# Attention over all keys, first layer: scores and exponentials issued by pairs of key tiles

**Profiler page.** One profiled execution on the slowest core, in us unless ns is written; L12 is line 12 of the kernel. 1 busy time (PEld: TensorE's weight loads), 2 busy tenths in 40 slices (PEclk: granted clock), 3 DMA queues, 4 the chain that ended last, 5 costly groups with the idle time before them and its releaser, 6 DMA issues.

```text
span 3859.2 us, 96244 instructions
## 1 busy us (share of the span) xinstructions
PE 3611.5 (94%) x36619; PEld 3190.7 (83%) x36619; DVE 3307.5 (86%) x4543; ACT 1546.6 (40%) x2046; POOL 677.4 (18%) x572
## 2 busy tenths in 40 slices
PE   4999999999999999999799999999999999999997
PEld 3777777777777777777699999999999999999997
DVE  5998888888989888889788888888888888878886
ACT  6888777887787778778000000000000000000000
POOL 6022222111222221112210111011110111101110
PEclk8999999999999999999799999999999999999998
DMA  3666666666766666666111111111111111111110
GB/s 93 207 207 195 199 198 200 198 199 197 208 192 200 197 200 198 198 197 189 55 44 47 38 48 48 47 47 39 47 48 47 47 39 53 48 47 34 53 42 28
DMA packets 200267, 445.87 MB, mean 116 GB/s; under 512 B 12048, under 2 KB 28944, under 8 KB 199952
## 3 DMA queue, kind: packets, MB, share of 16 engines
q1 hardware_dynamic: 163712, 340.03, 29.3%
q10 hardware_dynamic: 29184, 79.70, 6.1%
q0 software_dynamic: 7056, 21.08, 2.0%
HBM read 361.01 MB, written 79.76 MB: 114 GB/s over the span
## 4 chain that ended last, share of the span: by engine, by line
PE 67%; DVE 17%; issue 10%; ACT 2%; DMA 2%; POOL 1%; DVEq 1%; SPq 0%; ACTq 0%; POOLq 0%
PE acc L1017 37%; PE acc L999 12%; PE acc L987 11%; DVE p_sb L852 7%; PE maskT L975 4%; DVE p_sb L732 3%; DVE p_sb L749 2%; DVE e_sb L741 2%; DMA adj_sb<-in_adj_dram 1%; DVE es L691 1%; PE aux L1055 1%; DVE oc L863 1%; PE aux L1072 1%; ACT e_sb L591 1%; DVE es L694 0%
## 5 line engine op out<-in xcount | busy, mean ns | idle before, releaser
L1017 PE MATMUL acc<-v,p_sb 128*128 128x129 f32 (+1 forms) x16384 | 1865.3, 276 | 72.5 <-DVE p_sb L852 65.6
L1017 PEld LDWEIGHTS acc<-v,p_sb 128*128 128x128 f32 x16384 | 1847.8, 193 | 87.3 <-DVE p_sb L852 77.5
L852 DVE SCALAR_TENSOR_TENSOR p_sb<-v_raw,xT_hi,m_sb 128x512 f32<-128x512 uint8 (+2 forms) x2048 | 1540.2, 805 | 291.7 <-PE acc L1017 289.0
L999 PEld LDWEIGHTS acc<-v_raw,p_sb 128*128 128x128 f16 x12288 | 789.3, 98 | 311.4 <-issue 65.7
L999 PE MATMUL acc<-v_raw,p_sb 128*128 128x129 f16 (+1 forms) x12288 | 882.0, 220 | 46.8 <-DVE p_sb L732 42.1
L591 ACT ACTIVATE e_sb<-acc,beta_n,beta_s 128x512 f32<-128x512 f32 x1024 | 802.2, 785 | 252.3 <-PE acc L987 250.6
L741 DVE TENSOR_TENSOR e_sb<-e_sb,m_sb 128x1024 f32<-128x1024 f32 x512 | 650.7, 1271 | 184.4 <-ACT e_sb L591 175.6
L732 DVE TENSOR_TENSOR p_sb<-e_sb,p_sb 128x1024 f16<-128x1024 f32 x512 | 657.3, 1284 | 0.0
L587 ACT CAST m_sb<-maskT 128x1024 uint8<-128x1024 bf16 (+1 forms) x512 | 518.6, 1013 | 64.7 <-PE maskT L975 31.1
L975 PE MATMUL maskT<-ident_b,adj_sb 128*128 128x128 bf16 x4096 | 397.8, 220 | 38.0 <-issue 38.0
L987 PE MATMUL acc<-xT_hi 128*128 (+1 forms) x1024 | 391.0, 382 | 1.0 <-ACT e_sb L591 1.0
(11 more groups left out here) (132 smaller groups left out, 1432.5 us busy)
## 6 DMA issues: line engine op xcount, KB each, us to landing
adj_sb<-in_adj_dram SPq DMA_DIRECT2D x256, 1024.0 KB, 5.4
mask_scratch<-m_sb ACTq DMA_DIRECT2D x128, 512.0 KB, 3.1
m_sb<-mask_scratch SPq DMA_DIRECT2D x128, 512.0 KB, 3.3
v_raw<-src_scratch ACTq DMA_DIRECT2D x16, 512.0 KB, 3.5
v<-in_x_dram SPq DMA_DIRECT2D x8, 512.0 KB, 3.7
xb<-in_x_dram POOLq DMA_DIRECT2D x16, 256.0 KB, 6.1
x_scratch<-xb POOLq DMA_DIRECT2D x16, 256.0 KB, 4.0
h_scratch<-hb POOLq DMA_DIRECT2D x16, 256.0 KB, 2.8
```

What stands on the lines that cost most here:

```text
L852: ins = dve.scalar_tensor_tensor(out=p_sb[:, u % PRING, k, :], in0=v0_flat[:, ds((b % 2) * KB + k * BLK, BLK)], scalar=call[:, k, ds(jt, 1 ...
L999: ins = pe.matmul(acc0(t), weights[:, wh, t * P:(t + 1) * P], v0[:, ds((q * UNR + u) * (2 * VP) + vh * VP, VW)], start=(first and t % 2 == ...
L1017: ins = pe.matmul(acc1(k, t), p_sb[:, u % PRING, k, t * P:(t + 1) * P], v1_flat[:, ds(jt * HW + k * VW, VW)], start=(first and t % 2 == 0) ...
```

**Starting point.**

| what | us |
|---|---|
| median of 3 timed runs | 3860.16 (3857.27 to 3860.85) |
| span of the profiled execution, the time that its profile gives | 3859.2 |
| TensorE busy, whole span | 3611.5 (94%) |
| VectorE busy, whole span | 3307.5 (86%) |
| ScalarE busy, whole span | 1546.6 (40%), nearly all in the first layer |
| 700 to 1300 us: TensorE, VectorE, ScalarE, GpSimd busy | 567.20, 530.45, 477.93, 114.78 of 600 |
| 100 to 1750 us: idle of TensorE before the value products | 43.6, of it 39.0 on VectorE's low halves |
| 100 to 1750 us: idle of VectorE before the mask product | 173.6, of it 165.1 on the exponential |

**Reference program.**

```python
def _L0_gnn_ref(x, adj, beta):
    norm2 = jnp.linalg.norm(x, axis=1, keepdims=True)
    cos = beta * (x @ x.T) / (norm2 @ norm2.T + EPS)
    masked = cos + (1.0 - adj) * NEG
    P = jax.nn.softmax(masked, axis=1)
    return P @ x
...
h = jnp.maximum(_layernorm(x, axis=-1), 0.0)
x = x + _L0_gnn_ref(h, adj, L0_gnn_beta)
h = jnp.maximum(_layernorm(x, axis=-1), 0.0)
x = x + _L1_gnn_ref(h, adj, L1_gnn_ff0_w, ...)   # two heads, same adjacency
```

**Patch.** Scores are made for two key tiles in one go, in the two neighbouring banks, behind one wait for the exponential of the pair before; then come both mask transposes of the pair, then the values of two earlier tiles. ScalarE takes one exponential over 1024 columns for a pair. It casts the high half of every second pair (before: of the last of four), behind the next pair's exponential and ahead of that pair's mask copy. The values trail by 6 tiles in place of 7.

```diff
-LAG = (7, 2)
+LAG = (6, 2)
...
             def turn0(b, q, first=False, after=None):
-                for u in range(UNR):
-                    s = b * NT + q * UNR + u
...
-                    pair = b * (NT // 2) + q * (UNR // 2) + u // 2
-                    if u % 2:
-                        act.wait_ge(mask_done, s + 1)
-                        act.copy(mask_pair(q, u // 2), maskT[:, u // 2 % 2, :]).then_inc(mcopy_done, 1)
-                    elif not first:
+                    if not first:
                         act.wait_ge(p_made, pair - EBUF + 1)
-                    act.wait_ge(scores_done, s + 1)
-                    act.activation(e_sb[:, u // 2 % EBUF, (u % 2) * BLK:(u % 2 + 1) * BLK], scores[:, u % 2, :], ACT.Exp,
+                    act.wait_ge(scores_done, pair + 1)
+                    act.activation(e_sb[:, r, :], scores.rearrange("p h n -> p (h n)"), ACT.Exp,
                                    bias=beta_n[:, 0:1], scale=beta_s[:, 0:1]).then_inc(exp_done, 1)
-                    if u == 1 and not is_zero(b, q):
-                        last_high_weights(pair - 1, is_zero(b, q - 1))
-                    if u == LAG[0] - 1 and after:
+                    if r % 2 == 0 and not (first and r == 0):
+                        high_weights(pair - 1, (r - 1) % PRING, first or (is_zero(b, q - 1) and r == 0))
+                    if r == UNR // 2 - 1 and after:
                         after()
+                    act.wait_ge(mask_done, 2 * pair + 2)
+                    act.copy(mask_pair(q, r), maskT[:, r % 2, :]).then_inc(mcopy_done, 1)
...
-                    dve.wait_ge(exp_done, 2 * pair + 2)
+                    dve.wait_ge(exp_done, pair + 1)
                     dve.wait_ge(mcopy_done, pair + 1)
                     dve.tensor_tensor(e, e, mask_pair(q, r), ALU.mult).then_inc(pw_made, 1)
                     if not (first and r == 0):
                         low_weights(pair - 1, r - 1)
-                    if r == UNR // 2 - 1:
+                    if r % 2:
                         continue
...
+            def scores_of(b, q, r):
                 rows = ds(b * BLK, BLK)
...
+                    pe.wait_ge(exp_done, b * (NT // 2) + q * (UNR // 2) + r)
+                for h in range(2):
+                    keys = ds((q * UNR + 2 * r + h) * P, P)
+                    for i, (kk, rr) in enumerate(((xT_hi, xT_hi), (xT_hi, xT_lo), (xT_lo, xT_hi))):
+                        ins = pe.matmul(scores[:, h, :], kk[:, keys], rr[:, rows], start=(i == 0), stop=(i == 2))
                 ins.then_inc(scores_done, 1)
...
-                    if layer == 0:
+                    if layer == 0 and u % 2 == 0:
+                        scores_of(b, q, u // 2)
                         mask_T(b, q, u)
-                        scores_of(b, q, u)
+                        mask_T(b, q, u + 1)
```

More of the change, by code:

```diff
@@ L566, in sums, with high_weights @@
                     act.copy(oc_flat[:, i * 2 * VW:(i + 1) * 2 * VW], acc[:, bank, 0:2 * VW]).then_inc(sums_out, 1)
-            def last_high_weights(pair, first):
+            def high_weights(pair, r, first):
                 act.wait_ge(pw_made, pair + 1)
@@ L572, in last_high_weights @@
                     act.wait_ge(pv_done, 2 * (pair - PRING) + 2)
-                act.copy(p_16[:, PRING - 1, 0, :], e_sb[:, EBUF - 1, :]).then_inc(phi_made, 1)
+                act.copy(p_16[:, r, 0, :], e_sb[:, r, :]).then_inc(phi_made, 1)
             def turn0(b, q, first=False, after=None):
-                for u in range(UNR):
-                    s = b * NT + q * UNR + u
-                    if u == 0 and not first and not (is_zero(b, q - 1)):
+                for r in range(UNR // 2):
+                    pair = b * (NT // 2) + q * (UNR // 2) + r
+                    if r == 0 and not first and not (is_zero(b, q - 1)):
@@ L579, in turn0 @@
                         act.wait_ge(mask_out, (b * NQ + q - 1) * 16)
                         act.wait_ge(pw_made, b * (NT // 2) + (q - 1) * (UNR // 2))
-                    if u == 2 and not is_zero(b, q):
+                    if r == 1 and not is_zero(b, q):
                         act.wait_ge(mcopy_done, b * (NT // 2) + q * (UNR // 2))
                         store_mask(b * NQ + q - 1, q + NQ - 1)
-                    pair = b * (NT // 2) + q * (UNR // 2) + u // 2
-                    if u % 2:
-                        act.wait_ge(mask_done, s + 1)
-                        act.copy(mask_pair(q, u // 2), maskT[:, u // 2 % 2, :]).then_inc(mcopy_done, 1)
-                    elif not first:
+                    if not first:
@@ L624, in _ @@
                             ep0_rows(b, t)
-            last_high_weights(S1 // 2 - 1, False)
+            high_weights(S1 // 2 - 1, PRING - 1, False)
             sums(NB, 0)
@@ L977, in mask_T @@
                 ins.then_inc(mask_done, 1)
-            def scores_of(b, q, u):
-                keys = ds((q * UNR + u) * P, P)
+            def scores_of(b, q, r):
                 rows = ds(b * BLK, BLK)
-                if is_first(b, q) and u < 2:
+                if is_first(b, q) and r == 0:
                     pe.wait_ge(lo_done, 2 * NCH)
                 else:
-                    pe.wait_ge(exp_done, b * NT + q * UNR + u - 1)
-                for i, (kk, rr) in enumerate(((xT_hi, xT_hi), (xT_hi, xT_lo), (xT_lo, xT_hi))):
-                    ins = pe.matmul(scores[:, u % 2, :], kk[:, keys], rr[:, rows], start=(i == 0), stop=(i == 2))
+                    pe.wait_ge(exp_done, b * (NT // 2) + q * (UNR // 2) + r)
[3 more added lines that the diff above has]
+                        ins = pe.matmul(scores[:, h, :], kk[:, keys], rr[:, rows], start=(i == 0), stop=(i == 2))
                 ins.then_inc(scores_done, 1)
```

**Estimate beforehand.** TensorE was taken to bound the first layer at 6.2 us for two pairs; the ring's 6.5 to 6.7 plus statistics and sums' copies gave 6.9 against 6.86, times 256 about 10 us more: 3870 us, range 3805 to 3935.

**Outcome.** Run time went up by 1.1%.

The changed kernel takes 3901.65 us (median of 4 runs, 3896.93 to 3903.17); the kernel before took 3860.51 us beside it (4 runs). The ratio is 1.0108 with a 95% interval of 1.0093 to 1.0122: slower by 1.1%. The span of the profiled execution grew from 3859.2 to 3900.2 us, by 41.0 us, and nearly all of it lies in the first layer: from the first mask product to the last it takes 1785 us where it took 1745.

A forecast was written before the change was run, and what follows sets the result against it.

The forecast's parts named there:

- later copies of the sums: Once per block, sums' copies stand behind a 1024-column exponential while TensorE waits: some 1 to 2 us in each of 16 blocks.
- ring over two pairs: First layer, VectorE and ScalarE: closed chain of waits summing to 6.63 us, taken as 6.5 to 6.7, above TensorE's 6.2.
- VectorE's lighter load: VectorE loses a 0.75 us cast: alone pays little; the other side, shorter waits, at 6.65 us about 3806 us; faster 0.37.
- loop turns, block ends and waits: First layer, kernel before: the 0.6 us above TensorE's pace for two pairs, in which its value products wait for VectorE.
- scores' single buffering: First layer: the scores are no longer double-buffered; named without a size of its own.

The follow-up runs named there:

- all three edits: The changed kernel with the second slot's load held back, the sums' copies ahead of the exponential and the cast behind the mask copy: 3848.52 us, ratio 0.9953.

**Why the prediction was right in direction and short in size.**

The changed kernel is 1.08% slower (interval 0.93 to 1.22%); the prediction had it slower by about 10 us, from a ring of waits between VectorE and ScalarE and from later copies of the sums, with 3901.65 us inside its range of 3805 to 3935. The main cause is one that it didn't name. **At the end of each block TensorE jumps back to the start of its block loop and must wait for code, and the change made that wait longer by moving a data load ahead of it.** The jump took 3.71 us before and 5.07 us after. Held back until the next block's first scores, with nothing else altered, the load lets the jump take 3.74 us and brings the ratio from 1.0108 to 1.0039. Moved forward by 0.7 us in the kernel before, it makes the jump 6.04 us long and that kernel slower by 1.16%. That direction and range held is in part luck: the costs that were named and a saving on VectorE cancel in turns 1 to 6 of a block (a turn is eight key tiles), and 34 of the 41 us lie in turns 7 and 0, around the jump. With the load held back the kernel is still 0.39% slower, about 15 us, and most of that lies at the block ends too.

- **How the change moved the load.** The load of the second adjacency slot waits for the last mask transposes of a turn. The change puts both transposes of a pair ahead of 24 value products; before, the last tile's transposes were followed by three score products and 12 value products. TensorE's sequencer starts the jump while the last products still run. So the load went from 0.16 us behind the start of the jump to about 0.4 us ahead of it: half a microsecond decides.
- **How 1.4 us of jump become 2.5 us of block.** The standstill of TensorE, from the start of the last product before it to the start of the first one behind it, grew from 2.93 to 4.74 us, by 0.45 us more than the jump did; with the load held back it still is 3.40 us. That remainder is there because the jump starts later against the end of the work: 0.61 us ahead of the start of the last value product, where it started 1.11 us ahead. That the shorter products in the queue are the reason is argued, not tried. The longer standstill also meets the clock: TensorE's granted clock was at 1.2 in place of 2.4 GHz for 61 us between 100 and 1830 us, 31 us before, and six score products took 2.68 us there in place of 1.29.
- **The ring over two pairs** (mask product, low halves, cast, mask product, then ScalarE's cast and mask copy) was foreseen and is there. It was put at 6.5 to 6.7 us and takes 6.4 us where nothing disturbs it, against TensorE's 6.2. With the cast moved behind the mask copy a turn of the first block fell from 12.80 to 12.47 us, and the kernel's ratio from 1.0108 to 1.0053.
- **What the prediction sized too low is VectorE's lighter load.** It said that neither VectorE nor ScalarE sets the pace by its load, so that taking a cast from VectorE pays little. That is true of the stage as a whole and not of each turn: in turns 1 to 3 of a block, in which epilogue work runs too, VectorE was busy 99 to 100% of the time in the kernel before, by the trace's records, and TensorE's value products waited for its low halves. This wait fell from 39.0 us (100 to 1750 us) to 9.6 us (100 to 1790 us). With ScalarE's cast moved behind the mask copy, so that the ring is open, turns 1 to 3 take 39.23 us where they took 41.17 before the change, with VectorE at 99 to 100% again. In the changed kernel the ring uses this saving up: turns 1 to 6 take 80.07 us before and 80.05 us after. No run put the cast back on VectorE alone. With the cast moved, the load late and the sums early the kernel runs at 0.9953 of the time before (interval 0.9937 to 0.9968).
- **The step that failed is the block end.** It was put at 1 to 2 us for the sums' copies behind the wide exponential, and the jump there was left as it had been, among the "loop turns, block ends and waits". The wait for the sums was there, about 1.1 us a block and 17.1 us in all, but with the copies ahead of the exponential it fell to 0.4 us and the ratio only went from 1.0108 to 1.0095, within its interval: the next turn waited for VectorE instead, and turns 0 and 1 together took only 0.17 us less. The block end costs 2.47 us more in turns 7 and 0; holding the load back alone takes 1.45 us of it away. Of the rest, 0.47 us is the standstill that is still longer; how the remainder is made up is not shown.
- The scores' single buffering, named as a further risk, cost little: TensorE waited 8.3 us in all for the exponential before the scores.

The row that could have told was on the page before: 38.0 us of "issue" in front of the mask transposes, a single wait of over 2 us at each block end. It was taken over unchanged as a cost of the loop, while its length depended on when a data load was issued.

**What to carry to other kernels.**

A wait that the profile calls "issue", long and once per loop round, is to be looked up at its place in the trace: see whether the engine jumps back there and a packet arrives on the instruction queue during the jump. Where both are so, as here, try issuing a large load behind the jump in place of just ahead of it, for instance behind the first result of the next round; here that took 0.69 points off the ratio. When work is moved between engines, draw the closed chain of waits that the new order makes, and read each engine's busy share turn by turn, since an average over the stage hides turns in which it is full. When a wait off the loop's pace is removed, look into the next turn for where it comes back.

**What the runs showed of the hardware that was not expected.**

- TensorE's jump back to the start of the block loop took 3.3 to 4.5 us when no load was just ahead of it and 3.9 to 7.3 us when a 1 MB load had been issued 0.4 to 0.55 us ahead of it; VectorE's and ScalarE's jumps of the same loop took 0.06 and 0.05 us. The delay lies in the start of the 16,384-byte packet (0.9 to 1.6 us against 1.4 to 4.9 us behind the start of the jump), not in its own length, which was mostly 0.9 to 1.3 us in both. The Trainium skill, page "Runtime: NRT & Kernel Launch", section "Instruction fetch mechanics", states that a taken branch to a target outside the sequencer's instruction window forces a DMA fetch of the target page before execution goes on; the trace agrees, with one packet of this size on the instruction queue in each of the 14 jumps. That a load issued just ahead makes the fetch longer is shown by the runs here. Where in the DMA engines the packet waits no run here shows.
- The standstill was followed by the half clock at most block ends, 9 of 14 in the kernel before and 13 of 14 after the change: 31 us at 1.2 GHz in the first layer of the kernel before, 61 us after the change, 75 us in the kernel before with its load made early. With the load held back it was still 44 us, and 51 us with all three edits, where the jumps took 3.74 and 3.57 us.
- One exponential over 1024 columns took 1206 ns where two over 512 took 785 ns each: 364 ns saved for a pair, on an engine that didn't set the pace.
